# Attention and RWKV block: the products of k and v go to GpSimd, decay and r stay in PSUM

**Profiler page.** The page is one execution under the profiler, slowest core; times in us unless marked ns, Lnnn a source line. Parts: engine busy times, 40 slices in busy tenths (PEclk is TensorE's granted clock), DMA queues, the critical chain, the costliest instruction groups (busy, mean ns, idle before and its releaser), DMA issues. The chain is left out here.

```text
span 162.0 us, 2359 instructions; the slowest of 8 cores (156.4 to 162.0 us)
## 1 busy us (share of the span) xinstructions
PE 146.4 (90%) x880; PEld 102.3 (63%) x880; DVE 117.2 (72%) x148; ACT 71.6 (44%) x175; POOL 33.1 (20%) x38
## 2 busy tenths in 40 slices
PE   7499899899999999999999679995899759999993
PEld 5246684589569857899579346375877105557752
DVE  0006536799099999979999998999999963426704
ACT  3013822201488613655989626617954103513410
POOL 0000601120002000700439960060960000010000
PEclk9969999987999999999999996999999969999999
DMA  5999999993000000000441000000000000000102
GB/s 110 237 274 304 342 349 320 336 336 154 4 0 2 0 4 0 0 0 21 105 104 33 0 0 0 0 4 0 0 4 0 0 0 0 4 0 4 59 6 65
DMA packets 6027, 12.89 MB, mean 80 GB/s; under 512 B 928, under 2 KB 3872, under 8 KB 4992
## 3 DMA queue, kind: packets, MB, share of 16 engines
q1 hardware_dynamic: 6016, 12.74, 25.9%
HBM read 11.16 MB, written 0.52 MB: 72 GB/s over the span
## 5 line engine op out<-in xcount | busy, mean ns | idle before, releaser
L766 DVE TENSOR_TENSOR_SCAN states<-decay,states 128x1032 f32<-128x1032 f32 (+1 forms) x17 | 36.1, 2163 | 0.4 <-ACT decay L986 0.3
L753 DVE TENSOR_TENSOR states<-vrep,k_sb 128x1024 f32<-128x1024 f32 (+1 forms) x11 | 18.6, 1692 | 4.2 <-ACT vrep L994 4.2
L776 DVE TENSOR_TENSOR states<-states,r_sb 128x2048 f32<-128x2048 f32 (+1 forms) x9 | 18.3, 2043 | 0.0
L1207 POOL COPY states<-carry 128x8 f32<-128x8 f32 x8 | 11.6, 1452 | 13.1 <-PE bank L454 13.0
L454 PE MATMUL bank<-states,heads 128*32 128x512 f32 x64 | 10.4, 660 | 4.0 <-DVE states L776 4.0
L1196 POOL TENSOR_TENSOR ln_rstd<-ln_var,half_neg 128x1 f32<-128x1 f32 x4 | 4.3, 1068 | 47.9 <-DVE ln_var L806 36.0
L1212 POOL COPY carry<-states 128x8 f32<-128x8 f32 x8 | 10.7, 1340 | 15.2 <-DVE states L766 15.2
L406 PE MATMUL bank<-xm,Wv 128*128 128x128 f32 x64 | 9.3, 314 | 0.3 <-issue 0.3
L406 PEld LDWEIGHTS bank<-xm,Wv 128*128 128x128 f32 x64 | 8.9, 227 | 0.6 <-issue 0.5
L986 ACT ACTIVATE decay<-inv_diag 128x512 f32<-128x512 f32 x16 | 9.1, 638 | 0.1
L1042 ACT ACTIVATE xm<-bank,consts 128x128 f32<-128x128 f32 x24 | 6.8, 381 | 5.3 <-PE bank L397 5.3
(11 more groups left out here) (156 smaller groups left out, 276.3 us busy)
## 6 DMA issues: line engine op xcount, KB each, us to landing
Wv<-in_Wv SPq DMA_DIRECT2D x1, 1024.0 KB, 10.8
Wk<-in_Wk SPq DMA_DIRECT2D x1, 1024.0 KB, 13.1
Wr<-in_Wr SPq DMA_DIRECT2D x1, 1024.0 KB, 15.3
Wg<-in_Wg SPq DMA_DIRECT2D x1, 1024.0 KB, 17.9
Wo<-in_Wo SPq DMA_DIRECT2D x1, 1024.0 KB, 20.2
Wfk<-in_Wfk SPq DMA_DIRECT2D x1, 1024.0 KB, 22.6
Wfr<-in_Wfr SPq DMA_DIRECT2D x1, 1024.0 KB, 25.7
Wfv<-in_Wfv SPq DMA_DIRECT2D x1, 1024.0 KB, 27.4
```

Source lines behind the costliest of these rows:

```text
L753: v.tensor_tensor(st, v_rows, k_row, ALU.mult).then_inc(kv_ready, n)
L766: v.tensor_tensor_scan(st[:, cols], w[:, cols], st[:, cols], 0.0, ALU.mult, ALU.add).then_inc(scanned, GP // pieces)
L776: v.tensor_tensor(st, st, r_row, ALU.mult).then_inc(prod_ready, n)
L1207: g_.tensor_copy(states[:, buf(h, c), :, 0], first).then_inc(row0_ready, 1)
```

**Timings so far.**

| | us |
|---|---|
| median of 3 runs | 166.71 |
| the three runs | 165.53, 166.71, 183.9 |
| profiled execution, its own time | 164.09 |
| its span (slowest core) | 162.0 |
| PE busy in the span | 146.4 |
| DVE busy | 117.2 |
| ACT busy | 71.6 |
| POOL busy | 33.1 |

**Reference program.**

```python
# attention: x = v @ softmax(q @ k) + x
xa = _ln(x, ln1_w, ln1_b)
sx = concat([state[:, 1:2] - xa[:, :1], xa[:, :-1] - xa[:, 1:]], axis=1)
xxx = tanh((xa + sx * maa_x) @ maa_w1).reshape(b, l, 5, DM)
xxx = einsum('blfd,fde->blfe', xxx, maa_w2)
xm = xa[:, :, None] + sx[:, :, None] * (maa_stack + xxx)      # xk, xw, xv, xr, xg
w = exp(-exp(time_decay + tanh(xw @ td_w1) @ td_w2))
r, k, v = xr @ Wr.T, xk @ Wk.T, xv @ Wv.T
g = silu(xg @ Wg.T)
def step(s, rkvw):
    a = k_t[..., :, None] * v_t[..., None, :]
    out = einsum('bhi,bhij->bhj', r_t, u * a + s)
    s = a + w_t[..., :, None] * s
    return (s, out)
# out: normalised per head, gn_w, gn_b; x1 = x + og * g @ Wo.T
xc = _ln(x1, ln2_w, ln2_b)
sx2 = concat([state[:, 0:1] - xc[:, :1], xc[:, :-1] - xc[:, 1:]], axis=1)
xk2, xr2 = xc + sx2 * ffn_maa_k, xc + sx2 * ffn_maa_r
return x1 + sigmoid(xr2 @ Wfr.T) * (square(relu(xk2 @ Wfk.T)) @ Wfv.T)
```

**Patch.**

- GpSimd makes 14 of the 16 chunks' products of k and v (`products`); VectorE keeps the first two. GpSimd also makes the second half's token shift and the additions of `mix` for the second half and for the gate of the first, and the additions for xk2 and xr2 of the first half.
- `decay` (128 x 8 x 129 for each slot in SBUF) becomes one PSUM bank of 4 x 128, double-buffered, and a scan becomes two instructions of 512 columns. Its first column is exp(-200), which is 0, so that the carried state needs no extra column; a row has 128 columns, and the state after the last token is made apart (`last_products`, `wkv_carry`). `states` has 8 buffers instead of 6.
- The product with r reads r in PSUM, and r isn't copied to SBUF.
- On TensorE, w1, the decay's hidden layer and Wfk take one input made beforehand instead of two summed in PSUM, and the first half's gate bias is added to yw instead of multiplied by Wo on its own.
- The second half's values, keys and decay are projected ahead of the first half's gate; ScalarE's order follows.

```diff
@@ -25,11 +25,14 @@
 MIX_K, MIX_W, MIX_V, MIX_R, MIX_G = range(NMIX)
 ROW = TOK + 1
 HROW = T + 1
+NO_DECAY = 200.0
+DVE_KV = 2
+SROWS = 4
 PAIR = 2
 GP = 2
 CROWS = GP * SL
 NCH = SL * G // GP
-NS = 6
+NS = 8
 EPS = 1e-5
 LAST_COLS = 160
 FILL = 256
...
@@ -68,7 +71,7 @@
             return ctx.enter_context(nc.semaphore(name))
 
 
-        states = sb("states", P, NS, CROWS, HROW)
...
@@ -113,11 +116,12 @@
         tw, h_b = low_act[0:DD], low_act[DD:DD + DM]
         xm = [sb(f"xm{f}", P, SL, T) for f in range(NMIX)]
         xx = xm[MIX_G]
-        rate = inv_diag
-        k_sb, v_sb, r_sb, gate = (sb(n, P, SL, TOK) for n in ["k_sb", "v_sb", "r_sb", "gate"])
-
-
-        decay = sb("decay", P, SL, CROWS, HROW)
+        rate = sb("rate", P, NH, SL, HROW)
+        k_sb, v_sb, gate = (sb(n, P, SL, TOK) for n in ["k_sb", "v_sb", "gate"])
+        xx1 = sb("xx1", P, SL, T)
+
+
+        last_decay, last_kv = sb("last_decay", P, SL), sb("last_kv", P, SL, D)
         vrep = sb("vrep", P, G, SL, TOK)
         exp_n = vrep[:, 0:2, :, :].rearrange("p g s t -> p (g s t)").rearrange("p (n m) -> p n m", m=E)
...
@@ -231,6 +239,14 @@
 
 
         FIRST_BIASED = [1, 1, 1, 1, 0]
+
+        def kv_operands(h, c):
+
+            s, gp = divmod(c, G // GP)
+            now = slice(h * T, (h + 1) * T - 1)
+            v_rows = vrep[:, gp * GP:(gp + 1) * GP, :, now].rearrange("p g s t -> p (g s) t")
+            k_row = k_sb[:, s, now].unsqueeze(1).to_broadcast([P, CROWS, T - 1])
+            return states[:, buf(h, c), :, 1:T], v_rows, k_row
...
@@ -373,23 +389,18 @@
 
             def front_w1(h):
...
-                wide = claim(h, "w1")
-                parts = ((wide[:, 0:T], 0, P), (w1_bank[DD:DD + DM, 0:T], P, NMIX * DM))
-
-                pe.wait_ge(w1x_ready, SL)
-                for s in range(SL):
-                    pe.wait_ge(xa_ready, NH * SL)
-                    for ps, lo, hi in parts:
-                        mm(ps, maa_w1[:, s, lo:hi], xa[:, s, h * T + 1:(h + 1) * T + 1], start=(s == 0), stop=False)
-                    pe.wait_ge(sx_ready, h * SL + s + 1)
-                    for ps, lo, hi in parts:
-                        last = mm(ps, maa_w1x[s][:, lo:hi], sx[:, s, toks(h)], start=False, stop=(s == SL - 1))
+                ps = claim(h, "w1")
+                pe.wait_ge(xx1_ready, 1)
+                for s in range(SL):
+                    mm(ps[:, 0:T], maa_w1[:, s, 0:P], xx1[:, s, :], start=(s == 0), stop=(s == SL - 1))
+                for s in range(SL):
+                    last = mm(ps[DD:DD + DM, T:2 * T], maa_w1[:, s, P:NMIX * DM], xx1[:, s, :], start=(s == 0), stop=(s == SL - 1))
                 last.then_inc(front_filled, 1)
...
@@ -417,12 +428,10 @@
 
             def td_hidden(h):
 
-                pe.wait_ge(mixed[MIX_W] if h > 0 else xm_ready[MIX_W], h + 1)
+                pe.wait_ge(xm_ready[MIX_W], h + 1)
                 ps = claim(h, "td1")
-                shares = [xm[MIX_W]] if h == 0 else [xa[:, :, h * T + 1:(h + 1) * T + 1], xm[MIX_W]]
-                for i, x in enumerate(shares):
-                    for s in range(SL):
-                        last = mm(ps[0:DD, 0:T], td_w1[:, s, :], x[:, s, :], start=(i == 0 and s == 0), stop=(i == len(shares) - 1 and s == SL - 1))
+                for s in range(SL):
+                    last = mm(ps[0:DD, 0:T], td_w1[:, s, :], xm[MIX_W][:, s, :], start=(s == 0), stop=(s == SL - 1))
                 last.then_inc(front_filled, 1)
...
@@ -508,22 +520,17 @@
 
                 pe.wait_ge(w_landed["Wfk"], 16)
                 ps = slots(claim(0, "fk"))
-                pe.wait_ge(xc_ready, 1 + SL)
+                pe.wait_ge(xk2_ready, SL)
                 for o in outs:
-                    for w, x in ((w_proj["Wfk"], xc[:, :, 1:HROW]), (wfk_x, sx2[:, :, toks(0)])):
-                        if o == 0 and w is wfk_x:
-                            pe.wait_ge(sx2_ready, SL)
-                            pe.wait_ge(sx2_first_ready, 1)
-                            pe.wait_ge(wfk_x_ready, SL)
-                        for s in range(SL):
-                            last = mm(ps[:, o, :], w[:, s, o, :], x[:, s, :], start=(w is not wfk_x and s == 0), stop=(w is wfk_x and s == SL - 1))
+                    for s in range(SL):
+                        last = mm(ps[:, o, :], w_proj["Wfk"][:, s, o, :], xk2[:, s, toks(0)], start=(s == 0), stop=(s == SL - 1))
                 if outs[-1] == SL - 1:
                     last.then_inc(front_filled, 1)
 
...
@@ -573,49 +584,46 @@
             spread(0)
             spread(1)
             td_out(0)
+            front_xnT(1)
             spread(2)
             spread(3)
             project(0, "k", "Wk", MIX_K, range(1, SL))
-            front_xnT(1)
+            project(0, "r", "Wr", MIX_R)
+            front_w1(1)
             front_w1_gate()
-            project(0, "r", "Wr", MIX_R)
-            mix(0, MIX_G)
-            front_w1(1)
-            wkv_bonus(0)
             mix(1, MIX_V)
             mix(1, MIX_K)
             wkv_reduce(0, 0)
+            mix(1, MIX_W)
+            mix(1, MIX_R)
+            project(1, "v", "Wv", MIX_V)
+            project(1, "k", "Wk", MIX_K)
+            td_hidden(1)
+            wkv_bonus(0)
+            mix(0, MIX_G)
+            td_out(1)
+            wkv_reduce(0, 1)
+            project(1, "r", "Wr", MIX_R)
             project(0, "g", "Wg", MIX_G)
-            mix(1, MIX_W)
-            project(1, "v", "Wv", MIX_V)
-            mix(1, MIX_R)
-            td_hidden(1)
             wkv_bonus_out(0)
-            wkv_reduce(0, 1)
-            project(1, "k", "Wk", MIX_K)
-            td_out(1)
             wkv_reduce(0, 2)
-            project(1, "r", "Wr", MIX_R)
             wkv_reduce(0, 3)
             back_residual(0)
             head_means(0, y, y_ready, mean_of, mean_filled)
             mix(1, MIX_G)
-            back_bias(0, range(0, 1))
             head_means(0, sq, sq_ready, var_of, var_filled)
-            back_bias(0, range(1, SL))
+            wkv_reduce(1, 0)
             back_wo(0)
-            wkv_reduce(1, 0)
             project(1, "g", "Wg", MIX_G, range(0, 3), last_part=False)
             back_xcT(0)
             back_shift(0)
             project(1, "g", "Wg", MIX_G, range(3, SL))
             wkv_bonus(1)
-            back_fk(range(0, 2))
             wkv_reduce(1, 1)
-            back_fk(range(2, SL))
+            back_fk(range(0, SL))
             wkv_bonus_out(1)
+            wkv_reduce(1, 2)
             back_fr(0)
-            wkv_reduce(1, 2)
             wkv_reduce(1, 3)
             back_residual(1)
             head_means(1, y, y_ready, mean_of, mean_filled)
...
@@ -729,50 +735,45 @@
                 c_row = head_bank[:, 0:T].unsqueeze(1).to_broadcast([P, SL, T])
                 v.tensor_tensor(bonus_v[:, :, toks(h)], v_sb[:, :, toks(h)], c_row, ALU.mult).then_inc(bonus_v_ready, 1)
 
-            def wkv_kv(h, c, n=1):
+            def wkv_kv(h, c):
 
                 s, gp = divmod(c, G // GP)
-                if c == 0:
-                    dve.wait_ge(k_ready, 1 if h == 0 else KEYS_READY[h])
-                if h == 0 and s == 1:
-                    dve.wait_ge(k_ready, KEYS_READY[h])
-                if c < G // GP:
-                    if h == 0:
-                        dve.wait_ge(spread_ready, GP * (gp + n))
-                    else:
-                        for landed in vrep_landed[gp:gp + n]:
-                            dve.wait_ge(landed, 16 * GP * G)
-                freed = h * NCH + c + n - 1 - NS
-                if freed >= 0:
-                    dve.wait_ge(reduced, freed // (G // GP) + 1)
-                    if freed < NCH:
-                        dve.wait_ge(carried, freed + 1)
-                v_rows = vrep[:, gp * GP:(gp + n) * GP, :, toks(h)].rearrange("p g s t -> p (g s) t")
-                k_row = k_sb[:, s, toks(h)].unsqueeze(1).to_broadcast([P, n * CROWS, T])
-                st = states[:, buf(h, c):buf(h, c) + n, :, 1:HROW].rearrange("p b r t -> p (b r) t")
-                v.tensor_tensor(st, v_rows, k_row, ALU.mult).then_inc(kv_ready, n)
+                dve.wait_ge(k_ready, 1)
+                dve.wait_ge(spread_ready, GP * (gp + 1))
+                v.tensor_tensor(*kv_operands(h, c), ALU.mult).then_inc(kv_ready, 1)
 
             def wkv_scan(h, c):
 
-                s = c // (G // GP)
-                dve.wait_ge(kv_ready, h * NCH + c + 1)
+                n = h * SL + c // (G // GP)
                 dve.wait_ge(row0_ready, h * NCH + c + 1)
-
-                w, st = decay[:, s, :, :].rearrange("p a t -> p (a t)"), states[:, buf(h, c), :, :].rearrange("p a t -> p (a t)")
-                pieces = GP if h == 0 and c == 0 else 1
-                for g in range(pieces):
-                    dve.wait_ge(decay_ready, (h * SL + s) * GP + (g + 1) * GP // pieces)
-                    cols = slice(g * CROWS * HROW // pieces, (g + 1) * CROWS * HROW // pieces)
```

(247 more changed lines are left out.)

49 lines of the change are left out of this document (25 added, 24 removed), and 6 rows, old and new, of the table FRONT_BANKS.

**Predicted.** VectorE was taken to set the pace between 48 and 132 us (busy 82.3 of 84), before a serial tail of 30 us. 166.7 - 17 of VectorE's work + 6 given back = 155.7 us, range 149.5 to 163.

**Effect.** Change in run time: +3.6%.

The changed kernel takes 174.51 us (median of 4 runs, 171.13 to 176.77) against 166.12 us of the kernel before in the same comparison: a ratio of 1.036, 95% interval 1.0196 to 1.0524.

A forecast was written before the change was run, and what follows sets the result against it.

The forecast's parts named there:

- -17 us of VectorE's work: VectorE between 48 and 132 us: products, additions and a shift taken off, scan halves, carries and an addition given back, net about -17 us.
- 6 us given back for late values and waits: Allowance of 6 us for late values, GpSimd's place in the first half's layer norm chain, and TensorE becoming the limit.
- GpSimd's copies took 0.28 or 1.45 us: The same 8-column GpSimd copy took both times, the long one amid VectorE's work, mostly instructions reading two SBUF operands.
- The half on PSUM: With decay and r in PSUM, most of the wait seen in the 1.45 us copy was expected to go.
- The eight carries: Tiny carries added to VectorE's work between 48 and 132 us, perhaps 1.3 us for all eight.
- The price of a product: GpSimd's product of 1,016 columns: about 1.3 to 3.2 us; even 14 x 3.2 = 45 us fits into a stretch of 70.
- The prediction's case for a slower kernel: GpSimd and VectorE hold each other up, products cost 4.5 us or more, VectorE waits each chunk; near 172 us; slower 0.09.
- The tail: The kernel's last 30 us: a serial tail that the change hardly touches.

**Why the prediction was wrong.**

The prediction was 155.7 us, 11 us faster; the kernel became 6 us slower (ratio 1.036). Its sum was -17 us of VectorE's work and 6 us given back for late values and waits. Measured, the two stretches of VectorE that should have become shorter by the 17 us became shorter by 3.2, and its waits for TensorE grew by 9.5.

**What made the kernel slower than before: two longer waits for TensorE, and the first of them by the order of GpSimd's queue.** VectorE's wait for the first half's head means grew from 0 to 6.1 us (mean of the cores of one execution; 5.3 in another), its wait for the second half's from 3.8 to 7.2. The first comes from a small addition that was moved to GpSimd with the products: it completes the input of the gate's projection, and stands behind two products that wait about 3 us each for the DMAs of the second half's values. TensorE, whose order the program fixes too, idles for 4.14 us on the slowest core; the gate's projection then runs at nearly half its clock there (0.54 granted), 6.74 instead of 3.8 us, and the sums and means stand behind it. With that addition one product earlier, and nothing else changed, the wait fell to 0.3 us and the kernel from 171.63 to 164.99 and 165.28 us on one chip, just below the kernel before (165.68 to 167.80). The prediction had named late values and a TensorE that becomes the limit, with 6 us for all of it. This step failed: it had not asked what else stands in GpSimd's queue behind a wait.

**What ate the gain: VectorE's instructions are held by GpSimd's long ones.** The prediction saw that GpSimd's copies took 0.28 or 1.45 us and concluded that GpSimd waits for VectorE, and that most of this goes with decay and r in PSUM. The half on PSUM was right: scans and products with r keep their length, 2.29 us for 2,048 columns, while GpSimd works. The step that failed on the side of the gain is what it left out: VectorE's remaining instructions without a PSUM operand, which now wait for the GpSimd product in progress. The eight carries (eight columns each, made on VectorE after the last token of a chunk), priced at 1.3 us by the prediction, took 7.8 (at the 0.20 of the shortest they would take 1.6), six multiplications of `mix` 6.9 (4.0 without GpSimd's products), the gate's weighting 1.8 and its bias 2.8 (0.7 each without): 12 us in all on the slowest core; over the cores the carries took 5.7 to 9.0 us. VectorE's busy time over the span fell from 117.2 to 112.6 us, 4.6 instead of 17; with the 12 us of being held that is about the 17 of the prediction, whose sum of the work itself was right. With all products back on VectorE and the rest of the change kept, the kernel took 167.33 us (one execution), within the range of the kernel before on that chip (166.53 to 167.96), where the changed kernel stands 3 to 4% above it: the move of fourteen products, as it was done, cost time. With GpSimd's order mended it saved some 2 us (164.65 and 165.45 on that chip). With the carries on ScalarE the first stretch fell from 50.0 to 45.1 us; alone this left the kernel slower than before, for it ended in the same 6.1 us of waiting, but with the order mended as well the kernel took 161.15 to 162.43 us, 0.970 of the kernel before (0.990 on another chip). Some of this gain is the plain work of the carries, 2.3 us when nothing holds them, and was not measured apart.

The Trainium skill, in "GPSIMD Engine Reference", Specifications, says that GpSimd shares its SBUF interfaces with VectorE and contends with instructions that have two SBUF inputs or run in a two-port mode. The trace agrees: the multiplication of two SBUF operands took 1.15 instead of 0.67 us. It agrees for the carry with a single operand (1.85 us each) only if that one ran in such a mode, which "VectorE: DVE Perf Modes", Mode 2×_2P, allows for a multiplication by a scalar in fp32; no run here shows the mode itself.

**The price of a product was right.** The prediction put it between 1.3 and 3.2 us; it is 2.34. It was GpSimd's throughput that was asked about, and that was hardly short: 32.6 us of products in a stretch of 90, and VectorE waited for a product once, 1.9 us for the first. The prediction's case for a slower kernel ended near 172 us, about what was measured, but by products of 4.5 us or more for which VectorE waits at each chunk. Neither happened, so that its number fits is luck.

**The tail was right, its beginning was not.** The prediction took the last 30 us for a serial tail that hardly changes. From the second half's head means to the last output all cores take 23.7 us before and after. But the wait ahead of it grew by 3.4 us, since the first half's feed-forward layer on TensorE (Wfk and Wfr) comes later and stands ahead of the last sums: on the slowest core the last product with r ended at 137.7 us, Wfk had begun only at 131.41, and the last sums began at 142.27. Wfk starts 28.1 us after the first half's head means (mean of the cores), and 18.7 in the kernel before. From one half's head means to the other's the kernel before takes 40.1 us and the changed one 41.6, although VectorE's share of that fell by 1.9; there VectorE's time was no longer what ended last. Being held has a part in it: with all products back on VectorE the weighting and the bias ahead of TensorE's product with Wo take 3.2 us less, Wo starts 3.2 us and Wfk 2.2 us earlier after the means, this wait is 3.2 us, and means to means 40.5. The rest, the new order on TensorE, is read from the traces; a kernel that mends it alone was not tried, nor one that frees `mix` and the gate's two instructions from being held.

**What to carry to other kernels.**

Before work goes to an idle engine, write down that engine's queue in order, with what each entry waits for, and look for short entries that someone urgent needs behind long or waiting ones; moving one addition by one place was worth 6.5 us here. Then look at what the giver still has to do while the helper works: work that GpSimd takes over in 2.3 us pieces can cost each small VectorE instruction on SBUF up to that much, unless it goes to ScalarE or reads from PSUM. And price the gain stretch by stretch, against the chain that is second in length, not from the busy time that disappears.

**What the runs showed of the hardware.**

- A VectorE instruction of eight columns lasted up to 2.37 us beside GpSimd's products of 2.34 us, and ended with them; with a single operand from SBUF it was held as well. Without such products the same instruction took 0.33 us on the average, and the multiplication alone on ScalarE, with GpSimd at work, 0.32.
- Scans and products with one operand in PSUM were not held: 1.20 us for 512 columns of the scan and 2.29 us for 2,048 of the product, with GpSimd at work.
- A two-input product of 1,016 columns on GpSimd takes 2.34 us, VectorE's 1.2. The Trainium skill has 4.50 and 2.29 us for an addition of 2,048 columns ("GPSIMD Engine Reference", Elementwise — side-by-side cycle accounting), and the trace agrees.
- Behind its idle time of 4.14 us TensorE took 6.74 us for a projection, at a granted clock of 0.54, that took 3.84 at 1.00; on another core it kept 1.00 and took 3.81 behind 3.63 us of idle time. The granted clock of the stretch from 48 to 138 us is 0.83, and 0.96 in the kernel before. The same program on the cores of one execution ended between 161.8 and 171.1 us, at clocks of 0.947 and 0.900 (163.3 and 169.8 us at 0.948 and 0.889 on another chip).
